# First experts' results added into the node rows in memory, one scatter at a time; the merge reduced to a plain norm; expert weights requested during the gates

## Chip, cores, metric

One Trainium2 chip, one of its cores. The metric is the device time of one execution in microseconds. Three runs of the kernel before gave 4375.1, 4379.49 and 4379.93 us; the median, 4379.49 us, is what the change is measured against.

## What is computed

Four residual blocks in a row on 6250 nodes of 256 features: an edge-conditioned graph layer, a top-2 mixture of experts, a weighted graph convolution with a two-layer head, and a top-1 mixture of experts. Everything is fp32 for the result.

```
x = x + _L0_gnn_ref(_layernorm(x), edge_index, edge_attr_64, ...)
x = x + _L0_ffn_ref(_layernorm(x)[None], ...)[0]     # 8 experts, hidden 512, sum of the two best
x = x + _L1_gnn_ref(_layernorm(x), edge_index, edge_weight, ...)
x = x + _L1_ffn_ref(_layernorm(x)[None], ...)[0]     # 8 experts, hidden 1024, the best one
```

In the first expert layer a node's two experts are summed without a weight: `out = einsum('ted,te->td', y, mf)` with `mf` a 0/1 mask.

## The kernel before

The nodes are 49 tiles of 128 rows. The program is a row of stages, each a block of five engine programs that ends in a barrier (`Core.clear`), so nothing of one stage overlaps the next. The stages that the change touches, with their places in the trace:

- **First gate** (`gate_dispatch`, name g0, 1579 to 1783 us). SP loads a tile of x1 (L742), DVE normalizes it (L820), TensorE transposes it and computes 8 scores, DVE picks the two best experts of seven tiles at a time (`select`), and POOL scatters each normalized row to its two experts' regions of `xs` (L949, 98 scatters, then 8 blank ones at L954). ACT starts with the square root for the norm (L864), then writes the code of each row (L872) and copies the rows for the second expert (L874). A row's code is where its result shall go.
- **First experts** (`experts`, name x0, 1783 to 2257 us). 106 chunks of 128 rows, all of one expert each. TensorE transposes (L2218), multiplies up (L2231) and down (L2241); DVE adds the bias into `y`, which has two buffers (L2316); POOL scatters `y` by the code to `ys` (L2285) and after each one issues one small scatter of sorted edges (`Spread.step`, L2026), which belongs to the next graph layer. Node degrees are computed beside it (`Degrees`). `ys` has a slot of its own for each of a node's two results, so no two scatters write the same row.
- **Merge** (`rows_pass`, name m0, 2257 to 2353 us). In seven groups of seven tiles: load x1 (L253) and both results (L256), add them (L282, L292), store the sum as x2 (L331), layer norm statistics (L301, L308), square root on ACT (L342), scale (L311, L314), normalized rows into `agg` (L324) and out to y2 (L346).
- **Second gate** (g1, 3589 to 3945 us). As the first, with a hidden layer of 1024 on TensorE in front of the scores. TensorE sets its pace.

Both gates fetch the weights of the experts that come after them with `Prefetch`: its `start` puts the loads on SP (L973), ahead of the gate's own loads since both are programs of the same block, and its `finish` lets ACT wait for all of them:

```
@block.scalar
def _(act):
    act.wait_ge(self.sem, 16 * len(self.items))
```

This program of ACT is placed ahead of the gate's ACT program, so the square root at L864 comes behind the wait. In the experts POOL's program reads, for chunk n in buffer u:

```
pool.wait_ge(out_done, n + 1)
if old(n, 2):
    pool.wait_ge(stored[u], (n // 2) * 16)
pool.indirect_dma_start(out=ys, ..., in_=y[:, u], in_offset=None).then_inc(stored[u], 16)
```

Of the kernel before, what the change touches and what calls it, by code (L numbers as in the profile page):

```python
# [7 lines left out]
FP32 = mybir.dt.float32  # L8
# [75 lines left out]
XS_ROWS = (NULL + 1) * P  # L84
HELD = 4 * GROUP
PIECES_OF = 6


def static(t):
# [567 lines left out]


@phase
def gate_dispatch(c, name, x_in, mv, eps, ident, consts, wg, bg_row, top, chunks, xs, rows_id, expert, starts, w1=None, b1=None, beside=None):  # L660

    nc = c.nc
    E = EXPERTS
# [5 lines left out]
    with ExitStack() as ctx:  # L669
# [45 lines left out]
        placed = c.sem(name + "_placed")  # L715
        tailed = c.sem(name + "_tailed")
        blanked = c.sem(name + "_blanked")
        nulled = c.sem(name + "_nulled")
        filled = c.sem(name + "_filled")
        passed = c.sem(name + "_passed")  # L720
        per = 16 * GROUP * top
        block = ctx.enter_context(nc.Block())
        if beside is not None:
            beside(block)

        def own_rows(t):
            return rows[:, t % HELD, 0, D:2 * D] if whole else x[:, t % SLOT]

        def steps(body):
            for t in range(TILES + 4 + PIECES_OF):  # L730
                body(At(t, t % SLOT, None, TILES), t)

        @block.sync
        def _(sp):
            def body(at, s):
                if now := at(0):
                    t, v, i = now
                    if whole and t >= HELD and t % GROUP == 0:
                        sp.wait_ge(gone[t // GROUP % 4], (t // HELD) * per)
                    if t >= SLOT:  # L740
                        sp.wait_ge(normed, t - (SLOT - 1))
                    sp.dma_start(own_rows(t), tile_rows(x_in, t)).then_inc(loaded[v], 16)  # L742
            steps(body)
            sp.wait_ge(nulled, 1)
            sp.dma_start(xs[NULL * P:XS_ROWS, :], blank[:]).then_inc(filled, 16)
            sp.wait_ge(filled, 16)

        @block.vector
        def _(dve):
# [112 lines left out]
        @block.scalar  # L862
        def _(act):
            nc.scalar.activation(sd[:], mv[:, :, 1], ACT.Sqrt, bias=eps[:, 0:1]).then_inc(root, 1)  # L864
            act.wait_ge(blanked, 1)

            def body(at, s):
                if now := at(2):
                    t, v, i = now
                    act.wait_ge(normed, t + 1)  # L870
                    act.sem_inc(passed, 1)
                    last = nc.scalar.activation(rows[:, t % HELD, :, code], rows_id[:, t], ACT.Copy)  # L872
                    if top > 1:
# [12 lines left out]
                g, piece = divmod(s - 4 - GROUP, GROUP)  # L886
                if whole and s >= 4 + GROUP and g < GROUPS and piece == 0:
                    act.wait_ge(shifted, g + 1)
                    act.sem_inc(passed, 1)
                    nc.scalar.activation(probs[:, 1], probs[:, 0], ACT.Exp).then_inc(raised, 1)  # L890
            steps(body)

        @block.tensor
        def _(pe):
# [1240 lines left out]


@phase
def experts(c, name, xs, ys, chunks, expert, starts, ident, hid, w1, b1, w2, b2, beside=None, slots=None, degrees=None, units=None):

# [10 lines left out]
    with ExitStack() as ctx:  # L2150
# [125 lines left out]
        if addressed:  # L2276
            @block.gpsimd
            def _(pool):
                def body(n, u):
                    pool.wait_ge(out_done, n + 1)  # L2280
                    pool.sem_inc(passed, 1)  # L2281
                    if old(n, 2):
                        pool.wait_ge(stored[u], (n // 2) * 16)
                        pool.sem_inc(passed, 1)  # L2284
                    pool.indirect_dma_start(out=ys, out_offset=bass.IndirectOffsetOnAxis(ap=rows_at[:, n:n + 1], axis=0),  # L2285
                                            in_=y[:, u], in_offset=None).then_inc(stored[u], 16)
                    if units is not None:
                        units.step(pool, n)
                for n in range(chunks):
                    body(n, n % 2)  # L2290
                if units is not None:
                    units.finish(pool)
                for v in range(2):
                    pool.wait_ge(stored[v], 16 * (chunks // 2))

        @block.vector
        def _(dve):
            def body(s, u):
# [26 lines left out]
                if runs(s) and addressed:  # L2325
                    dve.wait_ge(loaded[u], (s // 2) * 16 + 16)
                    code = x[:, u, width - 4:width - 3]
                    if whole:
                        if old(s, 2):
                            dve.wait_ge(out_done, s - 1)  # L2330
                        nc.vector.tensor_copy(kept[:, u], x[:, u, D:])
                    nc.vector.tensor_scalar(rows_at[:, bass.ds(s, 1)], code, slots[:, bass.ds(s, 1)], None, ALU.max).then_inc(noted, 1)
                if degrees is not None and runs(s):
                    degrees.vector_slot(dve, s, u)
            if degrees is not None:
# [21 lines left out]
def const_arrays():  # L2357
# [13 lines left out]
        "steps": np.arange(STEPS1, dtype=f)[None, :],  # L2371
        "node_ids": np.arange(NODES_PAD, dtype=np.int16)[None, :],
        "iota": np.arange(UNITS * P, dtype=f)[None, :],
        "rows_id": (CHUNKS0 * P + np.arange(TOP0)[None, None, :] * NODES_PAD + np.arange(TILES)[None, :, None] * P + q[:, None, None]).astype(f),
        "rows_code": (CHUNKS1 * P + np.arange(TILES)[None, :, None] * P + q[:, None, None]).astype(f),
        "regions": np.broadcast_to(np.arange(EXPERTS, dtype=f)[None, :] * REGION, (P, EXPERTS)).copy(),
        "slots": (np.arange(CHUNKS0)[None, :] * P + q[:, None]).astype(f),
# [14 lines left out]
def all_rows(b):  # L2392
    e, n = b.shape
    return b.rearrange("(o e) n -> o e n", o=1).broadcast_to([P, e, n])


def program(nc, a, out):
    with ExitStack() as ctx:
        c = Core(nc, ctx)
        rows = {k: c.dram(k, [NODES_PAD, D], FP32) for k in ("xn0", "x1", "x2", "y2", "x3")}  # L2400
        ids_src = c.dram("ids_src", [EDGES_PAD], BF16)
        rec0 = c.dram("rec0", [EDGES_PAD, REC0], I32)
        rec1 = c.dram("rec1", [REC1_ROWS, REC1], I32)
# [4 lines left out]
        ys = [c.dram("ys0", [CHUNKS0 * P + TOP0 * NODES_PAD, D], FP32)]  # L2408

        ident = c.sb(ctx, "ident", [P, P], FP32)  # L2410
        eps = c.sb(ctx, "eps", [P, 1], FP32)
# [67 lines left out]
        with ExitStack() as ctx_f:  # L2479
# [7 lines left out]
            fetch = Prefetch(c, "l0x", [(w1[:, :, k * HID0:(k + 1) * HID0], w1_by_k[k]) for k in range(KD)]  # L2487
                             + [(w1[:, :, KD * HID0:], a["b1_experts"]), (deg[:], deg_in),
                                (w2[:], a["L0_ffn_W2"].rearrange("e (k p) n -> p e k n", p=P)), (b2[:], all_rows(a["L0_ffn_b2"]))])
            gate_dispatch(c, "g0", rows["x1"], mv, eps, ident, consts, wg0, bg0, TOP0, CHUNKS0, xs[0], rows_id, expert, starts,  # L2490
                          beside=fetch.both)
            degrees = Degrees(c, ctx_f, deg, dinv, dinv_row, ident, iota)
            experts(c, "x0", xs[0], ys[0], CHUNKS0, expert, starts, ident, HID0, w1, None, w2, b2, slots=slots, degrees=degrees,
                    units=Spread(scatter, "x0u", CHUNKS0 // UNITS))

        w1 = c.sb(ctx, "w1_1", [P, KD, HID1], FP32)
        b1 = c.sb(ctx, "b1_1", [P, HID1 // P], FP32)
# [1 line left out]
        bg = c.sb(ctx, "bg1", [P, EXPERTS], FP32)  # L2499
        with ExitStack() as ctx_g:  # L2500
            agg = c.sb(ctx_g, "agg2", [P, KD, NODES_PAD], FP32)
            in_order = [ys[0][CHUNKS0 * P + k * NODES_PAD:CHUNKS0 * P + (k + 1) * NODES_PAD, :] for k in range(TOP0)]
            rows_pass(c, "m0", rows["x1"], in_order, None, TOP0, x_out=rows["x2"], norm=(eps, dinv, rows["y2"], None, None, agg), in_order=True,
                      beside=lambda b: scatter.part(b, "m0", SORTS))
            w = {k: c.sb(ctx_g, "s" + k, [P, KD, D], FP32) for k in ("W", "W1", "W2")}
            v = {k: c.sb(ctx_g, "s" + k, [P, KD], FP32) for k in ("b", "b1")}
            b2 = c.sb(ctx_g, "sb2", [P, D], FP32)
# [6 lines left out]
            second_graph(c, "o1", rows["x2"], agg, dinv_b, w["W"], v["b"], w["W1"], v["b1"], w["W2"], b2, ident, mv, rows["x3"])  # L2514

        with ExitStack() as ctx_f:
            expert = c.sb(ctx_f, "expert1", [1, CHUNKS1], I32)
# [5 lines left out]
            fetch = Prefetch(c, "l1x", [(w2[:], a["L1_ffn_Wd"].rearrange("e (k p) n -> p e k n", p=P)), (b2[:], all_rows(a["L1_ffn_bd"]))])  # L2523
            gate_dispatch(c, "g1", rows["x3"], mv, eps, ident, consts, wg, bg, TOP1, CHUNKS1, xs[1], rows_code, expert, starts, w1, b1,
                          beside=fetch.both)
            experts(c, "x1", xs[1], out, CHUNKS1, expert, starts, ident, HID1, w1, b1, w2, b2, slots=slots)


# [30 lines left out]
```

## Time and profile before

| what | value |
|---|---|
| median of three runs | 4379.49 us (4375.1 to 4379.93) |
| profiled execution, its own time | 4371.08 us |
| its span | 4369.3 us |
| TensorE busy | 3288.5 us, 75% |
| DVE busy | 2390.8 us, 55% |
| POOL busy | 2279.7 us, 52% |
| ACT busy | 897.2 us, 21% |
| memory traffic over the span | 485.07 MB, mean 111 GB/s |
| mean granted TensorE clock | 0.85 of full speed |

The busy shares are means over stages with different limits, and since each stage ends in a barrier, each has to be read by itself: which engine or queue is busy without a gap there, and what the first instruction of the stage waited for. Start times count from the start of the span.

### The profile page before, as it was taken

The numbers are of one execution on the slowest core, as the hardware profiler recorded it, in microseconds if no ns is written. First come the engines' busy times: TensorE is split into PE (matmuls) and PEld (weight loads), VectorE is DVE, ScalarE is ACT, GpSimd is POOL, SyncE is SP. The second block draws the span as 40 slices with busy tenths as digits, with TensorE's granted clock in tenths as the row PEclk, the third lists the DMA queues.
The fourth block names the chain that finished last, engine by engine and source line by source line (L and its number), as shares of the span: only waits on it lengthen the run. The fifth ranks groups of instructions, "written<-read, shape, count | busy, mean of one in ns | idle before, by whom it ended". The sixth has DMA issues, their size and how long they took to land. (4 is left out here: it accounts for less than half of the span.)

```text
span 4369.3 us, 77162 instructions
## 1 busy us (share of the span) xinstructions
PE 3288.5 (75%) x18935; PEld 2532.3 (58%) x18936; DVE 2390.8 (55%) x5998; ACT 897.2 (21%) x2636; POOL 2279.7 (52%) x2253
## 2 busy tenths in 40 slices
PE   5378788888887966699951666666666678988999
PEld 5245455555554555699941444444444478987998
DVE  6678787878886355477764444444444361221222
ACT  0123232323232231122210000000000024432332
POOL 0177777777776527444442777777777500121111
PEclk9689898989998975799975777777777699988999
DMA  2644554544444174222247333333333442122221
GB/s 99 206 125 129 128 134 128 134 127 132 130 129 124 54 225 140 64 63 63 64 146 258 106 106 106 106 106 106 106 106 106 87 153 86 57 87 60 56 55 45
DMA packets 447827, 485.07 MB, mean 111 GB/s; under 512 B 184329, under 2 KB 360506, under 8 KB 446842
## 3 DMA queue, kind: packets, MB, share of 16 engines
q0 software_dynamic: 106192, 274.75, 21.3%
q1 hardware_dynamic: 234224, 127.92, 11.3%
q10 hardware_dynamic: 107194, 79.88, 6.2%
q8 instruction: 92, 1.51, 0.1%
q14 instruction: 125, 1.02, 0.1%
HBM read 388.51 MB, written 93.76 MB: 110 GB/s over the span
## 5 line engine op out<-in xcount | busy, mean ns | idle before, releaser
L1760 POOL DMA_INDIRECT e_rows<-xn,e_rec x832 | 907.6, 1091 | 481.4 <-DMA e_rec<-rec 251.0
L1841 PE MATMUL e_pa<-e_rows,e_pick 128*128 x1928 | 712.6, 528 | 516.2 <-DVE e_pick L1785 498.1
L1760 POOL DMA_INDIRECT e_rows<-y,e_rec x868 | 823.0, 948 | 355.8 <-issue 204.4
L1841 PEld LDWEIGHTS e_pa<-e_rows,e_pick 128*128 128x128 f32 x1928 | 466.1, 261 | 762.2 <-issue 689.0
L1841 PE MATMUL e_pa<-e_msg,e_pick 128*128 128x256 f32 x1856 | 580.4, 439 | 203.7 <-DVE e_msg L1781 196.3
L1841 PEld LDWEIGHTS e_pa<-e_msg,e_pick 128*128 128x128 f32 x1856 | 345.4, 207 | 413.3 <-DVE e_msg L1781 237.7
L1785 DVE TENSOR_SCALAR e_pick<-node_ids,e_rec 128x128 f32 x964 | 295.3, 373 | 456.1 <-SPq L1716 233.8
L949 POOL DMA_INDIRECT xs<-g_rows,g_place x147 | 141.5, 963 | 514.4 <-DVE g_place L798 400.7
L2241 PE MATMUL x_po<-w,x_ht 128*128 x1744 | 403.1, 379 | 0.0
L1538 ACT ACTIVATE so_pick_lo<-iota,so_minus_lo 128x128 bf16<-128x128 f32 x832 | 249.8, 387 | 612.3 <-PE so_py L1553 432.6
L1830 PE MATMUL e_pe<-w_edge,e_attr 64*128 64x256 f32 x1856 | 354.1, 461 | 2.1 <-DVE so_moved L1087 2.1
L2241 PEld LDWEIGHTS x_po<-w,x_ht 128*128 128x128 f32 x1744 | 319.1, 190 | 36.7
L1781 DVE TENSOR_TENSOR e_msg<-e_rows,e_pe 128x512 f32<-128x512 f32 x464 | 315.9, 681 | 20.5 <-PE e_pe L1830 19.7
L1793 DVE TENSOR_TENSOR agg<-agg,e_pa 128x256 f32 x482 | 201.5, 418 | 200.1 <-PE e_pa L1841 198.3
L2316 DVE TENSOR_TENSOR x_y<-x_po,b 128x256 f32<-128x256 f32 x162 | 68.8, 425 | 409.1 <-PE x_po L2241 409.1
L609 ACT ACTIVATE o_h<-o_pb,o_b_both 128x128 f32<-128x128 f32 x98 | 30.6, 364 | 1205.2 <-PE o_pb L645 1205.2
L1793 DVE TENSOR_TENSOR agg_t<-agg_t,e_pa 128x256 f32 x464 | 194.7, 420 | 147.7 <-PE e_pa L1841 143.5
L2285 POOL DMA_INDIRECT out<-x_y,x_rows_at x56 | 53.7, 959 | 370.9 <-DVE x_y L2321 364.3
L1830 PEld LDWEIGHTS e_pe<-w_edge,e_attr 64*128 64x128 f32 x1856 | 151.1, 199 | 151.8 <-issue 138.6
L1778 DVE TENSOR_TENSOR e_pick<-node_ids,e_rec 128x256 f32 x464 | 196.4, 423 | 61.0 <-issue 31.1
L2285 POOL DMA_INDIRECT ys<-x_y,x_rows_at x106 | 102.9, 971 | 219.9 <-DVE x_y L2316 212.7
L2231 PE MATMUL x_ph<-x_xt,w 128*128 128x128 f32 x1792 | 211.7, 277 | 0.0
(305 smaller groups left out, 4825.6 us busy)
## 6 DMA issues: line engine op xcount, KB each, us to landing
e_attr<-in_attr_pairs ACTq DMA_DIRECT2D x464, 64.0 KB
x_x<-xs SPq DMA_DIRECT2D x56, 258.0 KB, 3.0
e_rows<-y,e_rec POOLq DMA_INDIRECT x868
x_x<-xs SPq DMA_DIRECT2D x106, 130.0 KB
so_ids<-ids_src ACTq DMA_DIRECT2D x64, 208.0 KB
e_rows<-xn,e_rec POOLq DMA_INDIRECT x832
m_r<-ys SPq DMA_DIRECT2D x14, 896.0 KB, 14.7
w<-in_L_ffn_Wd SPq DMA_DIRECT2D x1, 8192.0 KB
```

The costliest lines, as they stand in the source:

```text
L949: pool.indirect_dma_start(out=xs, out_offset=bass.IndirectOffsetOnAxis(ap=place[:, t, k:k + 1], axis=0), in_=rows[:, t % HELD, k], in_offs ...
L1538: last = nc.scalar.activation(self.pick_lo[:, v, j], self.consts["iota"][:, 0:P], ACT.Abs, bias=self.minus_lo[:, h, a:a + 1])
L1760: pool.indirect_dma_start(out=rows[:, u, k], out_offset=None, in_=table, in_offset=bass.IndirectOffsetOnAxis(ap=rb[:, u, k, row_word:row_w ...
L1778: nc.vector.tensor_tensor(pick[:, u % 2], node_ids[:, bass.ds(shift, P)].unsqueeze(1).broadcast_to([P, PAIR, P]), ids[:, :, 1].bitcast(FP3 ...
L1781: nc.vector.tensor_tensor(msg[:, u % 2], rows[:, bass.ds(slot, 1)].rearrange("p o k d -> p (o k) d"), pe_edge[u % 2][:, :, 0:D], ALU.mult) ...
L1785: last = nc.vector.tensor_scalar(pick[:, u % 2, k], node_ids[:, bass.ds(shift, P)], ids[:, k, 0:1].bitcast(FP32), ids[:, k, 2:3].bitcast(F ...
L1793: nc.vector.tensor_tensor(at_tile, at_tile, pa[u % 2][:, 0:D].rearrange("p (k n) -> p k n", k=KD), ALU.add).then_inc(added, 1)
L1830: last = nc.tensor.matmul(pe_edge[u % 2][:, k, 0:D], at[q, u], w_edge[q], start=True, stop=True)
L1841: last = nc.tensor.matmul(pa[u % 2][:, 0:D], pick[:, u % 2, k], moving, start=k == 0, stop=k == PAIR - 1)
L2231: last = nc.tensor.matmul(ph[v][b][:, m % 4], w, x_t[:, v, k], start=k == 0, stop=k == KD - 1)
L2241: last = nc.tensor.matmul(po[v][:, 0:D], h_t[:, v, m], w2[:, bass.ds(e, 1), m].rearrange("p o n -> p (o n)"), start=m == 0, stop=m == kh - 1)
L2285: pool.indirect_dma_start(out=ys, out_offset=bass.IndirectOffsetOnAxis(ap=rows_at[:, n:n + 1], axis=0), in_=y[:, u], in_offset=None).then_ ...
```

## The change

Three things change together.

- The results of the first experts are no longer written to `ys`. The scatter adds them into the rows of x1 in memory (`compute_op=ALU.add`). Since two scatters may now meet in a row, each one waits until the one before it has landed. `x1` gets 256 spare rows ahead of the node rows, into which the padding rows of the chunks are added; the first gate fills them with zeros.
- m0 reads x1 alone, stores no x2, and does the norm only.
- `Prefetch` goes from both gates. The weights are issued by ACT in the gate's own loop, from step 8 on one every third step (`LATE = 8`), and ACT waits for them after its last step. The first gate has 13 such loads (w1 in two halves, b1, w2 by expert, b2, the degree input), the second 9. In the second the 8 MB of w2 go by expert, too.

```diff
-        if beside is not None:
-            beside(block)
...
             sp.dma_start(xs[NULL * P:XS_ROWS, :], blank[:]).then_inc(filled, 16)
-            sp.wait_ge(filled, 16)
+            if spare is not None:
+                for k in range(SPARE // P):
+                    sp.dma_start(spare[k * P:(k + 1) * P, :], blank[:, 0:D]).then_inc(filled, 16)
+            sp.wait_ge(filled, 16 if spare is None else 16 + 16 * (SPARE // P))
...
+                n, rest = divmod(s - LATE, 3)
+                if n >= 0 and not rest and n < len(late):
+                    act.dma_start(*late[n]).then_inc(fetched, 16)
             steps(body)
+            act.wait_ge(fetched, 16 * len(late))
...
                         pool.wait_ge(stored[u], (n // 2) * 16)
                         pool.sem_inc(passed, 1)
+                    if accumulate and n:
+                        pool.wait_ge(stored[1 - u], (n + 1) // 2 * 16)
+                        pool.sem_inc(passed, 1)
                     pool.indirect_dma_start(out=ys, out_offset=bass.IndirectOffsetOnAxis(ap=rows_at[:, n:n + 1], axis=0),
-                                            in_=y[:, u], in_offset=None).then_inc(stored[u], 16)
+                                            in_=y[:, u], in_offset=None, compute_op=ALU.add if accumulate else ALU.bypass).then_inc(stored[u], 16)
...
-            rows_pass(c, "m0", rows["x1"], in_order, None, TOP0, x_out=rows["x2"], norm=(eps, dinv, rows["y2"], None, None, agg), in_order=True,
-                      beside=lambda b: scatter.part(b, "m0", SORTS))
+            rows_pass(c, "m0", rows["x1"], norm=(eps, dinv, rows["y2"], None, None, agg), beside=lambda b: scatter.part(b, "m0", SORTS))
```

SP at the start of the first gate (w_0, b_0 and deg are what the experts need, g_x the gate's tiles), before:

```order
L973 DMA w_0<-in_L_ffn_W 128x8x512 x2
L973 DMA w_0<-in_b_experts 128x8x4
L973 DMA deg<-deg_in 128x7632
L973 DMA w_0<-in_L_ffn_W 128x32x256
L973 DMA b_0<-in_L_ffn_b 128x2048
L733 UNCONDITIONAL_BRANCH
L742 DMA g_x<-x 128x256 x4
```

and now:

```order
L396 UNCONDITIONAL_BRANCH
L733 UNCONDITIONAL_BRANCH [waits barrier_Pool_Activation_PE_DVE_SP_release]
L742 DMA g_x<-x 128x256 x4
L742 DMA g_x<-x 128x256 [waits ln0_normed] x45
L745 DMA xs<-g_blank 128x260 [waits e0_got_at4]
```

The six weight loads are gone from SP, and the gate's tiles are its first loads after the barrier.

ACT in the first gate now, around the first of the 13 loads (the two activations are those of one tile):

```order
L875 ACTIVATE g_rows<-rows_id 128x2
L877 ACTIVATE g_rows<-g_rows 128x256
L896 DMA w_0<-in_L_ffn_W 128x8x512
L875 ACTIVATE g_rows<-rows_id 128x2
L877 ACTIVATE g_rows<-g_rows 128x256
```

The load stands behind the activations of the seventh tile; the others follow at every third tile.

DVE in the merge, one of seven groups before:

```order
L282 TENSOR_TENSOR m_r<-m_r 128x1792
L292 TENSOR_TENSOR m_z<-m_r,m_x 128x1792
L301 BN_STATS m_st<-m_z 128x6 x7
L308 BN_AGGR m_mv<-m_st 128x2 x7
L311 RECIPROCAL m_rs<-m_sd 128x7
L314 TENSOR_TENSOR m_rs<-m_rs,dinv 128x7
L324 TENSOR_SCALAR agg<-m_z,m_mv,m_rs 128x2x128 x7
```

and now:

```order
L303 BN_STATS m_st<-m_x 128x6 x7
L310 BN_AGGR m_mv<-m_st 128x2 x7
L313 RECIPROCAL m_rs<-m_sd 128x7
L316 TENSOR_TENSOR m_rs<-m_rs,dinv 128x7
L326 TENSOR_SCALAR agg<-m_x,m_mv,m_rs 128x2x128 x7
```

The two additions of a group are gone, and the norm reads the loaded rows.

## Rows read from the trace of the kernel before

**Rows 1.** Busy time by stretch: us, PE, PEld, DVE, ACT, POOL busy, PEclk, DMA share, GB/s.

```profile
1579.00:1612.00 33.00, 0.00 (x0) 0.00 (x0) 1.49 (x6) 0.34 (x1) 0.00 (x0) 0.50 1.00 362
1612.00:1637.50 25.50, 23.80 (x106) 20.68 (x106) 17.61 (x72) 8.46 (x34) 0.02 (x1) 0.50 0.29 83
1637.50:1783.00 145.50, 68.30 (x302) 61.03 (x300) 57.39 (x266) 16.52 (x65) 102.08 (x106) 0.50 0.38 125
1786.00:2240.00 454.00, 453.54 (x3587) 426.65 (x3588) 332.11 (x739) 120.93 (x425) 217.19 (x208) 0.99 0.21 62
2257.00:2353.00 96.00, 0.00 (x0) 0.00 (x0) 68.03 (x175) 2.11 (x7) 24.32 (x21) 0.50 1.01 336
3618.00:3946.00 328.00, 292.56 (x2562) 291.88 (x2562) 81.78 (x371) 135.86 (x463) 54.74 (x57) 0.92 0.19 66
```

**Rows 2.** Waits of ACT at the start of both gates: us, times, longest.

```profile
ACT g_sd L864 <- DMA b<-in_L_ffn_b: 39.8, 1, 39.8
...
ACT g_sd L864 <- DMA b<-in_L_ffn_bd: 36.1, 1, 36.1
```

**Rows 3.** Timeline, both gates: SP's first loads, DVE's last setup and first rows.

```profile
1579.34 1.02 SPq L973 DMA_DIRECT2D w<-in_L_ffn_W  x2
...
1580.45 0.11 DVE L809 COPY g_carry<-regions 128x8 f32<-128x8 f32 x1
1612.06 0.73 DVE L820 TENSOR_SCALAR g_rows<-g_x,mv,g_rs 128x256 f32<-128x256 f32 x2
...
3589.65 0.38 SPq L973 DMA_DIRECT2D w<-in_L_ffn_Wd  x1
...
3617.69 0.73 DVE L820 TENSOR_SCALAR g_rows<-g_rows,mv,g_rs 128x256 f32<-128x256 f32 x2
```

**Rows 4.** The gates' tile loads, by line: us from issue to landing.

```profile
DMA to landing us min/median/max: 1.9/2.0/8.1
```

**Rows 5.** Timeline of POOL in the first gate: first and last of 106 scatters.

```profile
1637.48 0.96 POOL L949 DMA_INDIRECT xs<-g_rows,g_place  x1 [71.27 <-DVE g_scores L832]
...
1770.60 0.96 POOL L954 DMA_INDIRECT xs<-g_blank,g_tail  x1 [0.30 <-issue]
```

**Rows 6.** Timeline of the merge: one group, the last product, the next stage's first load.

```profile
2257.17 0.39 SPq L253 DMA_DIRECT2D m_x<-x  x1
...
2272.10 2.39 DVE L301 BATCH_NORM_STATS2 m_st<-m_z 128x6 f32<-128x256 f32 x7
...
2276.01 2.37 DVE L324 TENSOR_SCALAR agg<-m_z,m_mv,m_rs 128x256 f32<-128x256 f32 x7
...
2345.32 2.35 DVE L324 TENSOR_SCALAR agg<-m_z,m_mv,m_rs 128x256 f32<-128x256 f32 x7
...
2353.33 1.39 SPq L973 DMA_DIRECT2D sW<-in_L_gnn_W  x3
```

**Rows 7.** The first experts' scatter, by line: duration ns, first and last start; landing.

```profile
L2285 POOL DMA_INDIRECT ys<-x_y,x_rows_at x106: 956/958/1492, 1797.5 to 2244.5; - x106
...
DMA to landing us min/median/max: 2.4/2.6/2.9
```

**Rows 8.** Timeline of POOL, one chunk of the first experts.

```profile
2002.91 0.96 POOL L2285 DMA_INDIRECT ys<-x_y,x_rows_at  x1 [1.77 <-DVE x_y L2316]
2004.17 1.01 POOL L2026 DMA_INDIRECT rec<-sorted,dest  x1 [0.30 <-issue]
2007.18 0.96 POOL L2285 DMA_INDIRECT ys<-x_y,x_rows_at  x1 [2.00 <-DVE x_y L2316]
```

**Rows 9.** Chain that ended last: last scatter of the last stage, from its waits.

```profile
4360.44 0.02 POOLq L2281
4360.46 0.08 issue
4360.54 0.02 POOLq L2284
4360.55 0.76 issue
4361.31 0.96 POOL out L2285
```

**Rows 10.** DMA issues (KB each, us to landing) and the scatters' queue.

```profile
q0 software_dynamic: 106192, 274.75, 21.3%
...
o_x<-x SPq DMA_DIRECT2D x49, 128.0 KB, 2.1
x<-o_y SPq DMA_DIRECT2D x49, 128.0 KB, 1.7
```

More of the change, by code:

```diff
@@ L86 @@
 PIECES_OF = 6
+LATE = 8
+SPARE = 2 * P
 def static(t):
@@ L659, in gate_dispatch @@
 @phase
-def gate_dispatch(c, name, x_in, mv, eps, ident, consts, wg, bg_row, top, chunks, xs, rows_id, expert, starts, w1=None, b1=None, beside=None):
+def gate_dispatch(c, name, x_in, mv, eps, ident, consts, wg, bg_row, top, chunks, xs, rows_id, expert, starts, w1=None, b1=None, late=(), spare=None):
     nc = c.nc
@@ L717, in gate_dispatch @@
         blanked = c.sem(name + "_blanked")
+        fetched = c.sem(name + "_fetched")
         nulled = c.sem(name + "_nulled")
@@ L2137, in experts @@
 @phase
-def experts(c, name, xs, ys, chunks, expert, starts, ident, hid, w1, b1, w2, b2, beside=None, slots=None, degrees=None, units=None):
+def experts(c, name, xs, ys, chunks, expert, starts, ident, hid, w1, b1, w2, b2, beside=None, slots=None, degrees=None, units=None, accumulate=False):
     nc = c.nc
@@ L2331, in body @@
                         nc.vector.tensor_copy(kept[:, u], x[:, u, D:])
-                    nc.vector.tensor_scalar(rows_at[:, bass.ds(s, 1)], code, slots[:, bass.ds(s, 1)], None, ALU.max).then_inc(noted, 1)
+                    nc.vector.tensor_scalar(rows_at[:, bass.ds(s, 1)], code, slots[:, u:u + 1] if accumulate else slots[:, bass.ds(s, 1)], None, ALU.max).then_inc(noted, 1)
                 if degrees is not None and runs(s):
@@ L2373, in const_arrays @@
         "iota": np.arange(UNITS * P, dtype=f)[None, :],
-        "rows_id": (CHUNKS0 * P + np.arange(TOP0)[None, None, :] * NODES_PAD + np.arange(TILES)[None, :, None] * P + q[:, None, None]).astype(f),
+        "rows_id": (SPARE + 0 * np.arange(TOP0)[None, None, :] + np.arange(TILES)[None, :, None] * P + q[:, None, None]).astype(f),
         "rows_code": (CHUNKS1 * P + np.arange(TILES)[None, :, None] * P + q[:, None, None]).astype(f),
@@ L2399, in program @@
         c = Core(nc, ctx)
-        rows = {k: c.dram(k, [NODES_PAD, D], FP32) for k in ("xn0", "x1", "x2", "y2", "x3")}
+        rows = {k: c.dram(k, [NODES_PAD, D], FP32) for k in ("xn0", "y2", "x3")}
         ids_src = c.dram("ids_src", [EDGES_PAD], BF16)
@@ L2407, in program @@
         xs = [c.dram("xs0", [XS_ROWS, ADDRESSED], FP32), c.dram("xs1", [XS_ROWS, WHOLE], FP32)]
-        ys = [c.dram("ys0", [CHUNKS0 * P + TOP0 * NODES_PAD, D], FP32)]
+        x1_table = c.dram("x1", [SPARE + NODES_PAD, D], FP32)
+        rows["x1"] = x1_table[SPARE:, :]
         ident = c.sb(ctx, "ident", [P, P], FP32)
@@ L2486, in program @@
             w1_by_k = a["L0_ffn_W1"].rearrange("e (k p) n -> k p e n", p=P)
-            fetch = Prefetch(c, "l0x", [(w1[:, :, k * HID0:(k + 1) * HID0], w1_by_k[k]) for k in range(KD)]
-                             + [(w1[:, :, KD * HID0:], a["b1_experts"]), (deg[:], deg_in),
-                                (w2[:], a["L0_ffn_W2"].rearrange("e (k p) n -> p e k n", p=P)), (b2[:], all_rows(a["L0_ffn_b2"]))])
+            late = ([(w1[:, :, k * HID0:(k + 1) * HID0], w1_by_k[k]) for k in range(KD)] + [(w1[:, :, KD * HID0:], a["b1_experts"])]
+                    + [(w2[:, e], a["L0_ffn_W2"][e].rearrange("(k p) n -> p k n", p=P)) for e in range(EXPERTS)]
+                    + [(b2[:], all_rows(a["L0_ffn_b2"])), (deg[:], deg_in)])
             gate_dispatch(c, "g0", rows["x1"], mv, eps, ident, consts, wg0, bg0, TOP0, CHUNKS0, xs[0], rows_id, expert, starts,
-                          beside=fetch.both)
+                          late=late, spare=x1_table[0:SPARE, :])
             degrees = Degrees(c, ctx_f, deg, dinv, dinv_row, ident, iota)
-            experts(c, "x0", xs[0], ys[0], CHUNKS0, expert, starts, ident, HID0, w1, None, w2, b2, slots=slots, degrees=degrees,
-                    units=Spread(scatter, "x0u", CHUNKS0 // UNITS))
+            experts(c, "x0", xs[0], x1_table, CHUNKS0, expert, starts, ident, HID0, w1, None, w2, b2, slots=slots, degrees=degrees,
+                    units=Spread(scatter, "x0u", CHUNKS0 // UNITS), accumulate=True)
         w1 = c.sb(ctx, "w1_1", [P, KD, HID1], FP32)
@@ L2501, in program @@
             agg = c.sb(ctx_g, "agg2", [P, KD, NODES_PAD], FP32)
-            in_order = [ys[0][CHUNKS0 * P + k * NODES_PAD:CHUNKS0 * P + (k + 1) * NODES_PAD, :] for k in range(TOP0)]
-            rows_pass(c, "m0", rows["x1"], in_order, None, TOP0, x_out=rows["x2"], norm=(eps, dinv, rows["y2"], None, None, agg), in_order=True,
-                      beside=lambda b: scatter.part(b, "m0", SORTS))
+            rows_pass(c, "m0", rows["x1"], norm=(eps, dinv, rows["y2"], None, None, agg), beside=lambda b: scatter.part(b, "m0", SORTS))
             w = {k: c.sb(ctx_g, "s" + k, [P, KD, D], FP32) for k in ("W", "W1", "W2")}
@@ L2513, in program @@
             aggregate_edges(c, "e1", rows["y2"], rec1, REC1, BLOCKS1, STEPS1, tab[1], node_ids, agg, beside=fetch.both)
-            second_graph(c, "o1", rows["x2"], agg, dinv_b, w["W"], v["b"], w["W1"], v["b1"], w["W2"], b2, ident, mv, rows["x3"])
+            second_graph(c, "o1", rows["x1"], agg, dinv_b, w["W"], v["b"], w["W1"], v["b1"], w["W2"], b2, ident, mv, rows["x3"])
         with ExitStack() as ctx_f:
@@ L2522, in program @@
             load_all(c, "code", [(rows_code[:], a["rows_code"])])
-            fetch = Prefetch(c, "l1x", [(w2[:], a["L1_ffn_Wd"].rearrange("e (k p) n -> p e k n", p=P)), (b2[:], all_rows(a["L1_ffn_bd"]))])
+            late = ([(w2[:, e], a["L1_ffn_Wd"][e].rearrange("(k p) n -> p k n", p=P)) for e in range(EXPERTS)]
+                    + [(b2[:], all_rows(a["L1_ffn_bd"]))])
             gate_dispatch(c, "g1", rows["x3"], mv, eps, ident, consts, wg, bg, TOP1, CHUNKS1, xs[1], rows_code, expert, starts, w1, b1,
-                          beside=fetch.both)
+                          late=late)
             experts(c, "x1", xs[1], out, CHUNKS1, expert, starts, ident, HID1, w1, b1, w2, b2, slots=slots)
```

## The prediction

> **What bounds the kernel now.** I read the busy time by stretch first, cut at the barriers, because every stage has its own limit, then for each touched stage the waits and the timeline of its first and last instructions, and for the scatters their landing times.
>
> The first gate opens with a stretch of 33 us in which no engine computes and the DMA engines are full (share 1.00, 362 GB/s) [rows 1]. ACT's square root waits 39.8 us there for the last expert weights; the second gate opens with the same wait, 36.1 us [rows 2], counted from ACT's last work in the stage before. After its opening the first gate is POOL's: 106 scatters from 1637.48 to 1770.60, one every 1.27 us, and behind the first of them nothing but issue gaps [rows 5]. The second gate is TensorE's (292.56 of 328 us) [rows 1]. The first experts are TensorE's, too: busy 453.54 of 454 us at a granted clock of 0.99, which is the 2.4 GHz level [rows 1]. The merge is the DMA engines': share 1.01 at 336 GB/s for 96 us, DVE busy 68.03 [rows 1].
>
> **The parts.** The sum is made against the profiled execution, 4371.08 us (span 4369.3). It lies 8.4 us under the median of the runs, 4379.49; I subtract from the median.
>
> *First gate.* SP's first load goes out at 1579.34, and DVE has its setup done at 1580.56 (1580.45 + 0.11) [rows 3]. A tile lands 2.0 us after its issue [rows 4], so the first rows can be normalized at 1581.4 where they were at 1612.06 [rows 3]: 30.7 us sooner. The first placed group moves with them, and then POOL's fixed row of 106 scatters, which sets the end. What stands against it: the weights are still the same bytes, about 33 us x 362 GB/s = 11.9 MB with the first tiles [rows 1], and now travel beside the tiles and scatters. The stage moved 11.9 + 25.5 x 0.083 + 145.5 x 0.125, 32 MB in all; over 174 us that is 186 GB/s, half of the 362 that the DMA engines reached. ACT issues the 13 loads, and POOL waits for ACT's row codes, but ACT is busy only 8.46 of 25.5 us [rows 1], the first load stands behind the seventh tile, and POOL takes 14 x 1.27 = 17.7 us per group of seven tiles where TensorE and DVE need about 14, so the lead grows. I take **-28 us** (bounds -31 for no collision, -20 if the loads halve the pace until POOL's first scatter, some 10 us).
>
> *Second gate.* First load at 3589.65, plus 2.0, is 3591.7 against 3617.69 [rows 3, 4]: 26.0 us sooner. ACT's nine loads go beside 292 us of TensorE work, with ACT busy 136 of 328 us [rows 1]. I take **-25 us** (-27 to -18).
>
> *Merge.* Gone are two of three loads, the x2 store and two additions. What is left of a group on DVE runs from 2272.10 to 2278.38 (2276.01 + 2.37), 6.3 us [rows 6]; seven are 44 us. The first load is 896 KB: 2.0 us as for a tile plus 0.92 MB / 362 GB/s = 2.5 us, so DVE starts at 2257.17 + 4.5. From the last product's end, 2347.67, to the next stage is 5.7 us [rows 6]. Together 2257.2 + 4.5 + 44 + 5.7 = 2311.4 against 2353.33: -42. A group then moves 1.83 MB in 6.3 us, 290 GB/s, under the 336 seen [rows 1] but not far; I take **-40 us** (-43 to -34). DVE is late next there. POOL's 21 small scatters (24.32 us busy) [rows 1] stay under it.
>
> *First experts.* Here a wait is added. Now one scatter starts every (2244.5 - 1797.5) / 105 = 4.26 us [rows 7], because TensorE delivers so. It lands 2.6 us after its start (2.4 to 2.9) [rows 7], inside the period, and the small scatter, which POOL has issued by 2.3 us after the start [rows 8], lies in the same gap, so it costs nothing. With the change scatter n+1 starts when n has landed plus POOL's way from a passed wait to the scatter: 4360.54 to 4361.31, 0.77 us [rows 9], say 0.80. So the period is the larger of 4.26 and L + 0.80, where L is the landing time of an adding scatter, and the cover is gone above L = 3.46. Behind that wait stand POOL's small scatters, then DVE, which needs `y` back after two chunks, then TensorE.
>
> The trace shows no adding scatter, so L is bounded. From below 2.6, if reading the destination overlaps the rest; a gain is excluded, since TensorE has no gap to give. From above a load and then the scatter: 2.1 us for 128 KB from memory [rows 10] plus 2.6 = 4.7. Between them: the part of a load that a store lacks, 2.1 - 1.7 = 0.4 [rows 10], plus the packets once more. The scatters' queue spends 0.213 x 16 x 4369 us on 274.75 MB [rows 10], 54 engine-us per MB, and 0.131 MB on 16 engines is 0.44 us. That makes L = 2.6 + 0.4 + 0.44 = 3.44, period 4.24: just under the 4.26 that TensorE takes. I take this value, because it counts both added things once and no completion twice. On the edge the spread of the landings (2.4 to 2.9) counts one way only; I put 0.1 us x 106 = **+10 us** (0 to +131: 4.7 + 0.80 - 4.26 = 1.24 us per chunk).
>
> The row has one read stream, from the buffer. The Trainium skill (Collectives: The Full Stack, section "The bandwidth ceiling: the fold count and why AG ≠ RS ≠ AR") says that an add in the DMA path needs two source reads, with two read descriptors per piece, and that it is these and not the adding that halves the rate. By that rule alone, which doubles the packets and adds no latency, L would be 3.04 and the term 0; no run here shows it yet.
>
> The two zero stores of 128 KB go behind SP's last tile load, with some 80 us of POOL's scatters to hide in: nothing. SP's own queue loses six loads in g0 and 14 in m0. The other stages keep their work.
>
> Sum: -28 - 25 - 40 + 10 = -83; 4379.5 - 83 = **4296 us**.
>
> **The rivals.**
> *A: forecast*, L below 3.7, a term of 0 to 27: 4287 to 4314, and 4270 with all gains at their ends (-101) and read against the profiled execution.
> *B: the adding scatter costs more*, L from 3.7 to 4.3, for instance because POOL's 0.96 us of descriptor work grows by half as well (3.44 + 0.48 = 3.9). 4.0 gives 4.8 per chunk, +57: 4343; 4.3 gives +89: 4376. For: the margin is 0.02 us. Against: the plain landing is so steady (2.4 to 2.9) that queueing plays no part yet.
> *C: slower.* The add reads the destination fully before it writes, and each scatter pays both ways: L = 4.7, period 5.5, +131: 4379.5 - 93 + 131 = 4418. It decides from 93 / 106 = 0.88 us over the period, L above 4.34; TensorE then idles a sixth of the stage. For: a row must be read before it can be written, and the serial wait shows all of it. Against: 128 rows on 16 engines can have their reads in flight together.
> *D: the late weights only move the wait.* If tiles and scatters queue behind the weights, the gates' 53 us stay and only the merge gains: 4379.5 - 40 + 10 = 4350. For: the opening shows the DMA engines full at 362 GB/s for 33 us [rows 1]. Against: the gates' means are half of that. By the Trainium skill (DMA: Bandwidth & Descriptors, section "Issuing engines are not separate DMA queues") the loads of ACT interleave with those of SP and POOL on the same 16 engines, whoever issues them.
>
> **Chances.** A 50, B 25, C 17, D 8 in 100. About 0.2%, 9 us, is what a measurement here can tell from no change, so faster means under 4371 and slower over 4388. A, D and nearly all of B are faster: 79 in 100. The upper edge of B and the lowest of C lie within: 4. The rest of C is slower: 17. The range runs from 4270 (A with every gain at its end) to 4375 (B to its end); it leaves out C and a little of B. A's own range is 4270 to 4325.
>
> **What would show it.** Right, if DVE's first rows come some 2 us after the gates' barriers, POOL's first scatter near 1609, the merge takes about 55 us with DVE and not the DMA share at its limit, and the scatters of the experts land in 3.0 to 3.7 us at a period of 4.3 to 4.4. Wrong, if the landing is above 4 us and DVE or TensorE wait in the experts for the scatter, or if POOL's scatters in the first gate grow beyond 1.27 us each while weights travel.

## The result, and the profile after

The changed kernel takes 4337.16 us (median of four runs, 4334.6 to 4339.98) beside 4377.3 us for the kernel before on the same chip: a ratio of 0.9913, 95% interval [0.9894, 0.9932]. That is 40 us faster where 83 were forecast; the time lies inside the range and close to rival B's 4343. The profiled execution has a span of 4335.9 us.

Cut at SP's first load of each stage (span times of before and after, us), the 33.4 us between the spans come out like this (the second experts, behind these stages, differ by 0.1):

| stage | before | after | difference | forecast |
|---|---|---|---|---|
| up to the first gate | 1579.34 | 1583.27 | +3.9 | 0 |
| first gate | 204.49 | 175.05 | -29.4 | -28 |
| first experts | 473.34 | 524.65 | **+51.3** | **+10** |
| merge | 96.16 | 59.97 | -36.2 | -40 |
| second graph layer | 1236.32 | 1239.09 | +2.8 | 0 |
| second gate | 357.03 | 331.15 | -25.9 | -25 |

Three of the four terms came within 4 us. The fourth, the adding scatters, came out five times as large. Busy time by stretch after (columns as in [rows 1]: us, PE, PEld, DVE, ACT, POOL, PEclk, DMA share, GB/s); the stretches are the first gate's opening, the inside of the first experts, the merge, the second gate:

```profile
1583.00:1609.00 26.00, 21.09 (x93) 18.13 (x94) 16.43 (x63) 7.88 (x31) 0.00 (x0) 0.50 0.79 259
...
1800.00:2240.00 440.00, 418.53 (x3162) 380.80 (x3161) 288.68 (x650) 106.32 (x372) 256.22 (x185) 1.00 0.34 57
2283.00:2343.00 60.00, 0.00 (x0) 0.00 (x0) 39.45 (x161) 2.11 (x7) 20.45 (x21) 0.50 0.77 216
3582.00:3910.00 328.00, 292.85 (x2562) 291.98 (x2562) 83.88 (x377) 136.16 (x463) 54.76 (x57) 0.92 0.29 96
```

Against [rows 1]: TensorE works from the first gate's opening on; the merge needs 60 us with its DMA share at 0.77 and no longer at 1.01; and in the first experts TensorE, which had no gap, now stands idle for 21.5 of 440 us although its clock is full. The idle time alone understates the loss: TensorE gets through 3162 matmuls in these 440 us where it had 3587 in 454 [rows 1], 9% fewer per us. The waits in that stage (us, times, longest), the last line SP's own:

```profile
POOL x L2295 <- DMA x<-x_y,x_rows_at: 159.4, 96, 2.1
DVE x_y L2326 <- DMA x<-x_y,x_rows_at: 146.4, 95, 2.9
...
PE x_px L2225 <- DMA x_x<-xs: 18.0, 54, 0.7
```

```profile
SPq L2213 <- DVE x_rows_at L2342: 322.8, 97, 4.8
```

POOL and DVE wait for the landing of a scatter, chunk after chunk, and TensorE behind them: the wait named for it is for the load of a chunk (`x_x`), SP issues that load only after DVE's `x_rows_at`, and this comes behind DVE's `x_y`. The scatter's own line (ns min/median/max, first and last start), to be held against [rows 7]:

```profile
L2295 POOL DMA_INDIRECT x<-x_y,x_rows_at x106: 1562/1601/2043, 1771.6 to 2270.4; - x106
```

The period is (2270.4 - 1771.6) / 105 = 4.75 us where it was 4.26, and 105 x 0.49 = 51 us is the whole loss of the stage. POOL's part of one scatter has gone from 0.96 to 1.60 us. One chunk on the timeline (start, duration, idle before):

```profile
2000.72 1.60 POOL L2295 DMA_INDIRECT x<-x_y,x_rows_at  x1 [1.74 <-DMA x<-x_y,x_rows_at]
...
2004.95 0.42 DVE L2326 TENSOR_TENSOR x_y<-x_po,b 128x256 f32<-128x256 f32 x1 [1.54 <-DMA x<-x_y,x_rows_at]
...
2005.61 1.60 POOL L2295 DMA_INDIRECT x<-x_y,x_rows_at  x1 [1.69 <-DMA x<-x_y,x_rows_at]
```

DVE's `x_y` and POOL's next scatter are let go by the same landing; POOL starts 0.66 us after DVE does. When the scatter landed is on record in add_only (below), which has the same scatters:

```profile
L2298 POOL DMA_INDIRECT x<-x_y,x_rows_at x106: 1562/1602/2037, 1801.5 to 2297.5; - x106
...
DMA to landing us min/median/max: 3.6/3.9/4.4
```

Its period is (2297.5 - 1801.5) / 105 = 4.72, so POOL's way from the landing to the next scatter is 0.82. In the changed kernel's own trace the last of a scatter's 16 completions comes 3.93 us after its start in the mean: 1.60 on POOL and 2.33 behind it, and again 0.82 to the next scatter. Before, the 2.6 us [rows 7] were 0.96 and 1.64.

### The profile page after: what moved, and what is told of

It is laid out like the page before. It is cut to its first block and busy times, and to the rows that moved or that the text cites. A ratio compares the mean times of both kernels' runs of the same rounds, so it can differ in the third digit from the quotient of the medians.

```text
span 4335.9 us, 77211 instructions
## 1 busy us (share of the span) xinstructions
PE 3319.8 (77%) x18935; PEld 2540.7 (59%) x18936; DVE 2360.3 (54%) x5984; ACT 898.4 (21%) x2636; POOL 2354.2 (54%) x2253
## 3 DMA queue, kind: packets, MB, share of 16 engines
q0 software_dynamic: 116368, 274.75, 23.2%
q8 instruction: 92, 1.51, 0.1%
## 5 line engine op out<-in xcount | busy, mean ns | idle before, releaser
L2295 POOL DMA_INDIRECT x<-x_y,x_rows_at x106 | 171.4, 1617 | 201.9 <-DMA x<-x_y,x_rows_at 169.8
```

## The experiments

Theory S: the loss lies wholly in the adding scatters standing one behind the other; what the gates and the merge give is unaffected by it. Rivals: the wait alone costs it (W), or the adding alone (T).

**late_only.** Late weights as in the change; scatter to `ys` and full merge as before.

```diff
-            experts(c, "x0", xs[0], x1_table, CHUNKS0, ..., accumulate=True)
+            experts(c, "x0", xs[0], ys[0], CHUNKS0, ...)
```

> The late weights of both gates alone; scatter, merge and x2 as before. In the changed kernel's trace the first gate is 29.4 us shorter and the second 25.9 us. Theory S (the loss of the change lies wholly in the serial adding scatters): both gains stay, the first experts go back to 473 us and the merge to 96 us, so 4377 - 55 = 4322 us, faster than the changed kernel. Rival: part of the gates' gain came from elsewhere, or the late loads leave something behind that the experts pay: over 4335 us.

Measured: 4323.35 us, 0.9868 [0.9849, 0.9888]. The gates' part is 55 us, and the change as a whole, with more in it, is slower than this part alone. In its trace the gates are 30.2 and 26.3 us shorter than before, and the first experts are back at 472.4 us; the merge, at 101.6, came out 5.5 us longer than before, the cause of which isn't known.

**add_only.** Adding scatter and plain norm as in the change; `Prefetch` kept in both gates.

```diff
-                          late=late, spare=x1_table[0:SPARE, :])
+                          beside=fetch.both, spare=x1_table[0:SPARE, :])
```

> The adding scatter and the plain norm alone, weights fetched at the start of the gates as before. Theory S: the first experts stay at about 525 us (+51), the merge at 60 us (-36), so 4377 + 15 = 4392 us, slower than before. Rival (the late loads make the experts slow): the experts near 473 us and the whole near 4341 us.

Measured: 4390.25 us, 1.0034 [1.0023, 1.0045]. By itself this part is a loss: the first experts take 522.3 us and the merge 59.1, so the merge doesn't pay for the scatters. -54.7 for the one part and +12.2 for the other make -42.5, and the change measured -40.1: the parts add up.

**wait_plain.** The change with every wait in place, but plain writes; the node rows are overwritten, so the addition is left out.

```diff
-  in_=y[:, u], in_offset=None, compute_op=ALU.add if accumulate else ALU.bypass)
+  in_=y[:, u], in_offset=None, compute_op=ALU.bypass)
```

> The changed kernel with plain writes in place of adds, into the same rows and with the same wait for the scatter before; what is left out is the addition, so the node rows hold the last expert's result alone. Theory S: a plain scatter lands in 2.6 us, plus 0.7 to 0.8 to the next start is 3.4, under TensorE's 4.26, so the wait costs nothing and the whole is 4337 - 51 = 4286 us. Rival W (waiting for every scatter costs by itself, whatever the scatter does): the period stays near 4.7 us and the whole near 4337 us.

Measured: 4282.68 us, 0.9784 [0.9763, 0.9804]. Rival W falls: the serial wait costs nothing where a scatter lands within the period.

**add_own_rows.** Adding scatters, each into rows of its own and without the wait; the merge of the results into the node rows is left out.

```diff
-                    if accumulate and n:
-                        pool.wait_ge(stored[1 - u], (n + 1) // 2 * 16)
-                        pool.sem_inc(passed, 1)
```

> The changed kernel with adding scatters into a table where every result has a row of its own, as before, and so without the wait for the scatter before; what is left out is the merge of the results into the node rows. Theory S: POOL needs 1.6 + 0.3 + 1.1 + 0.3 = 3.3 us per chunk, the landing of 4.0 us is hidden in two buffers (8.5 us), so the period is 4.26 again and the whole 4286 us. Rival T (the longer descriptor work and the doubled reads slow the loads of the chunks or DVE, wait or no wait): the period stays over 4.5 us and the whole over 4310 us.

Measured: 4287.19 us, 0.9791 [0.9773, 0.9809]. Rival T falls too. The line of the scatter in the two runs:

```profile
L2295 POOL DMA_INDIRECT x<-x_y,x_rows_at x106: 954/1517/1759, 1769.6 to 2217.4; - x106
```

```profile
L2292 POOL DMA_INDIRECT ys<-x_y,x_rows_at x106: 1567/1766/2077, 1769.2 to 2216.9; - x106
```

The period is (2217.4 - 1769.6) / 105 = 4.26 in both. The wait makes the landing part of the period, and only the adding scatter's landing is too long for it: both are needed. The last run changes two things, the rows and the wait; wait_at_change, below, tells them apart.

The first of these lines (plain writes) raised a doubt about why an adding scatter takes POOL 1.60 us: here plain ones take 1.5 us, too. Theory K: the 1.60 us are the plain 0.96 and a wait for DVE, whose comparison `dg_node` lies under each scatter of the changed kernel.

**degrees_first.** The change, with DVE's two comparisons moved ahead of the bias addition.

```diff
                     nc.vector.tensor_copy(x_t[:, u], px[u][:]).then_inc(x_copied, 1)
+                if degrees is not None and runs(s):
+                    degrees.vector_slot(dve, s, u)
...
                 if degrees is not None and runs(s):
-                    degrees.vector_slot(dve, s, u)
+                    degrees.vector_weigh(dve, s, u)
```

(`vector_slot` now ends after `dg_node`; `vector_weigh` is its rest, `dg_weighted`.)

> The changed kernel, but DVE makes its two degree comparisons ahead of the bias addition and not behind it, so that they no longer run under POOL's scatter. If an adding scatter takes POOL 1.57 to 1.60 us whatever DVE does (its last three take 1.567 with DVE nearly idle), the landing stays at 4.0 us, the period at 4.7, the time between 4330 and 4342. Rival K: the 1.60 us are the plain 0.96 us and 0.64 us of waiting for DVE's comparison, which lies under it in every chunk; then the scatter takes 0.96 here, lands 3.4 us after its start, the period is 4.26 and the time 4287.

Measured: 4378.1 us, 0.9999 [0.999, 1.0009]: 41 us slower than the change, which neither side expected. Its last chunk with node degrees and the next, on the timeline:

```profile
2296.45 0.78 DVE L2099 TENSOR_TENSOR dg_weighted<-dg_tile,deg 128x1200 bf16<-128x1200 bf16 x1
2296.61 2.07 POOL L2300 DMA_INDIRECT x<-x_y,x_rows_at  x1 [1.50 <-DMA x<-x_y,x_rows_at]
...
2301.72 1.57 POOL L2300 DMA_INDIRECT x<-x_y,x_rows_at  x1 [1.76 <-DMA x<-x_y,x_rows_at]
```

K falls. An adding scatter takes 1.57 us (second POOL row) with no DVE instruction under way as it starts. What DVE adds is another thing: here `dg_weighted` runs already when the scatter starts, ends 0.62 us into it (2296.45 + 0.78 - 2296.61), and the scatter takes 0.50 longer. In the changed kernel the instruction under way at the start is `dg_tile`, which ends 0.16 us into the scatter and costs 0.03. The 0.46 us more on POOL moved the period to (2310.8 - 1772.2) / 105 = 5.13, 0.38 more, and 105 x 0.38 = 40 us is the difference of the two kernels. So the run missed as a test of the forecast time, but it doubles the disputed cost: POOL's part of a serial scatter goes nearly whole into the time.

**half_rows.** The change, but a scatter adds only 64 of its 128 rows; the other results are left out.

```diff
-  ap=rows_at[:, n:n + 1], axis=0), in_=y[:, u], ...
+  ap=rows_at[0:64, n:n + 1], axis=0), in_=y[0:64, u], ...
```

> The changed kernel, but each of the experts' scatters adds only the first 64 of its 128 rows (the other results are left out). If the price goes by row (POOL's work and the packets), the scatter takes POOL 0.8 to 1.0 us and lands some 3.0 us after its start, and the period falls to TensorE's 4.26: 4287 us. If the price is one of latency (read, then write, per scatter), POOL's time is nearly 1.5, the landing 3.8 or more, the period 4.5 or more, the time above 4310.

Measured: 4288.32 us (one run). The scatter's line, its last three on the timeline, and the queue (packets, MB, share of 16 engines):

```profile
L2295 POOL DMA_INDIRECT x<-x_y,x_rows_at x106: 1428/1774/2004, 1772.5 to 2222.2; - x106
```

```profile
2214.12 1.78 POOL L2295 DMA_INDIRECT x<-x_y,x_rows_at  x1 [1.22 <-DMA x<-x_y,x_rows_at]
...
2218.32 1.43 POOL L2295 DMA_INDIRECT x<-x_y,x_rows_at  x1 [1.13 <-DMA x<-x_y,x_rows_at]
...
2222.20 1.44 POOL L2295 DMA_INDIRECT x<-x_y,x_rows_at  x1 [1.16 <-DMA x<-x_y,x_rows_at]
```

```profile
q0 software_dynamic: 109584, 267.80, 22.3%
```

Half the rows save POOL only 0.14 of 1.57 us (1.43 in the last two): its price is mostly one per scatter, as the second reading had it. What comes behind POOL does fall: the scatters start (2222.2 - 1772.5) / 105 = 4.28 us apart in the mean; less 0.82 for POOL's way this puts the landing at 3.46 us, and less 1.77 for POOL's part it leaves 1.7 us where the whole scatter has 2.33. So the landing and POOL's way together are down at TensorE's 4.26, and the loss is gone: the time is the one that the first reading forecast, but POOL's part goes with the second.

**wait_at_change.** All of the change; the wait for the scatter before stands only where the expert changes. Chunks of one expert never share a node, so only their padding rows could meet, and these alternate between two sets of spare rows.

```diff
-                        pool.wait_ge(stored[1 - u], (n + 1) // 2 * 16)
+                        full = (n + 1) // 2 * 16
+                        if n < 3:
+                            pool.wait_ge(stored[1 - u], full)
+                        else:
+                            pool.wait_ge(stored[1 - u], full - 16 + ((numbers[n] - numbers[n - 1] + 7) & 8) * 2)
```

(`numbers[n]` is the expert of chunk n, read from the table that TensorE uses, too.)

> All of the change stays; a scatter waits for the one before only where the expert changes (chunks of one expert never share a node, and the padding rows alternate between two sets of spare rows). If the loss lies in waiting for each landing (theory S), at most 7 full waits of some 0.5 us and the first three chunks are left, the scatters start 4.26 us apart as TensorE delivers, and the time is 4337 - 105 x (4.75 - 4.26) = 4286 us, ratio 0.979. If adds into shared rows are slow by themselves (the run with own rows didn't have shared ones), the period stays above 4.5 us and the time above 4315.

Measured: 4287.3 us, 0.979 [0.9775, 0.9806], within 1.5 us of the 4286 expected, and the fastest of the kernels here that leave nothing out. The scatter's line, and the inside of the stage (columns as above):

```profile
L2303 POOL DMA_INDIRECT x<-x_y,x_rows_at x106: 1567/1904/2029, 1772.3 to 2221.3; - x106
```

```profile
1800.00:2200.00 400.00, 399.89 (x3179) 375.85 (x3178) 288.66 (x653) 106.73 (x375) 266.73 (x188) 1.00 0.43 63
```

The scatters are dearer than in the change (1.90 us on POOL) and TensorE has not a gap: what a scatter costs counts only while the next one waits for it.

**weights_first.** late_only, but SP issues the weights ahead of the tiles as before the change; only ACT's wait for them stands at the end of its program.

```diff
         def _(sp):
+            for item in late:
+                sp.dma_start(*item).then_inc(fetched, 16)
...
-                n, rest = divmod(s - LATE, 3)
-                if n >= 0 and not rest and n < len(late):
-                    act.dma_start(*late[n]).then_inc(fetched, 16)
```

> Late weights alone (the run of 4323 us: scatter and merge as before), but SP issues the weights ahead of the gate's tiles as before the change, and only ACT's wait for them stands at the end of its program. If the order on SP's queue holds the tiles back, DVE's first rows come 25 to 30 us after the barrier as before and the time is 4368 to 4380. If ACT's wait ahead of the square root was the whole cost, the time is 4323 to 4330.

Measured: 4378.95 us, 1.0006 [0.9997, 1.0015]: no gain at all.

```profile
1583.28 0.34 ACT L870 ACTIVATE g_sd<-mv,eps 128x49 f32<-128x49 f32 x1 [8.01 <-PEq L143]
...
1602.97 22.23 SPq L745 DMA_DIRECT2D g_x<-x  x13
1615.62 0.73 DVE L826 TENSOR_SCALAR g_rows<-g_x,mv,g_rs 128x256 f32<-128x256 f32 x2 [30.64 <-DMA g_x<-x]
```

ACT's square root is done at once, and DVE still waits 30.64 us, now by name for the tile behind the weights on SP's queue. Its first rows come 32.4 us after SP's first load at 1583.25, a little over the 25 to 30 expected and as late as before (1612.06 - 1579.34 = 32.7 us [rows 3]). The wait of 39.8 us that the profile showed at ACT [rows 2] hid another behind it that ends as late.

**gate_burst.** late_only, but ACT issues all the loads at the gate's first step.

```diff
-                n, rest = divmod(s - LATE, 3)
-                if n >= 0 and not rest and n < len(late):
-                    act.dma_start(*late[n]).then_inc(fetched, 16)
+                if s == 0:
+                    for item in late:
+                        act.dma_start(*item).then_inc(fetched, 16)
```

> Late weights alone (the run of 4323 us: scatter and merge as before), but ACT issues all the loads at the gate's first step, 13 and 9 of them, and waits for them at its end. SP's tiles are first on their own queue, which the run with the weights ahead of them on SP's queue showed to be what counts there. If that alone makes the gain, it is nearly all kept: tiles and weights share the 16 DMA engines for some 35 us, which costs between 2 and 12 us a gate; 4327 to 4345 us. Rival D: tiles queue behind weights on the same engines, whoever issues them; then the first rows come some 25 us late in both gates as in that run, and the time is 4370 to 4380.

Measured: 4341.23 us, 0.9925 [0.9908, 0.9941], within the expected span but not for its reason. DVE's first rows come at 1585.74, 2.1 us after SP's first load at 1583.66, and the first gate is only 4.5 us longer than in late_only (178.83 against 174.30): tiles and weights share the DMA engines, and rival D falls. The thirteen issues hold ACT there, too, from 1584.89 to 1610.38; it costs little because POOL's first scatter needs a whole group of tiles and came 28.5 us after SP's first load in the changed kernel anyway (1611.81 - 1583.27), against 31.1 here (1614.77). The second gate is 25 us longer (355.79 against 330.75). Its start:

```profile
3568.53 5.11 SPq L742 DMA_DIRECT2D g_rows<-x  x8
...
3569.90 19.54 ACTq L896 DMA_DIRECT2D w<-in_L_ffn_Wd  x8
...
3589.47 2.65 ACTq L896 DMA_DIRECT2D b<-in_L_ffn_bd  x1
3592.26 0.32 ACT L875 ACTIVATE g_rows<-rows_code 128x1 f32<-128x1 f32 x2 [23.37 <-issue]
```

Nine issues hold ACT for 22 us, so its work on the rows starts 23.7 us after SP's first load, where in the changed kernel it starts 2.6 us after it (3584.62 against 3582.03), and TensorE, which needs its activations, waits. Spread over the loop, each issue takes 0.35 to 0.64 us; in the burst it is 2.4 on average (19.54 for 8), and why is not shown. It is the issuing engine that the spreading spares.

## Why the prediction failed, point by point

- **First gate, -28: right** (-29.4). SP's first load is at 1583.27, DVE's first rows at 1585.48, POOL's first scatter at 1611.81, its last at 1745.34: still 1.27 us apart, so weights and scatters don't collide.
- **Second gate, -25: right** (-25.9).
- **Merge, -40: right within its bounds** (-36.2). DVE starts 5.4 us after the first load instead of 4.5, and the groups follow each other by (2331.08 - 2288.35) / 6 = 7.1 us on average (first statistics of the first group to those of the seventh) instead of 6.3, of which the late loads of the third and fourth are 2.28 + 1.66 us:

```profile
2288.35 2.38 DVE L303 BATCH_NORM_STATS2 m_st<-m_x 128x6 f32<-128x256 f32 x7 [19.41 <-DMA m_x<-x]
...
2303.07 2.38 DVE L303 BATCH_NORM_STATS2 m_st<-m_x 128x6 f32<-128x256 f32 x7 [2.28 <-DMA m_x<-x]
...
2311.40 2.39 DVE L303 BATCH_NORM_STATS2 m_st<-m_x 128x6 f32<-128x256 f32 x7 [1.66 <-DMA m_x<-x]
```

- **First experts, +10: the step that failed** (+51.3). The mechanism was the forecast's: period = the larger of 4.26 and landing plus POOL's way. The term that failed is L, the landing of an adding scatter: 3.44 forecast, 3.93 measured. Part by part:

| part of the period | forecast | measured |
|---|---|---|
| POOL's part of the scatter | 0.96 | 1.60 |
| behind POOL, until landed | 1.64 + 0.84 | 2.33 |
| POOL's way to the next scatter | 0.80 | 0.82 |
| sum, against TensorE's 4.26 | 4.24 | 4.75 |

POOL's way was right, and behind POOL 0.69 us came on top where 0.4 + 0.44 had been added. That these are close is partly luck: half the rows take 0.6 us away behind POOL (half_rows), more than half of the 0.44 that was to go with the rows, and the packets grew otherwise than assumed (next point). Missing is POOL: the forecast doubled the packets of the transfer and let POOL, which issues them, keep its 0.96 us, where it takes 0.64 more. Rival B named just that ("POOL's 0.96 us of descriptor work grows by half as well"), with a landing of 3.9, and got 25 in 100; what POOL does in the time is not shown. The landing lies between the forecast's two signs, 3.0 to 3.7 for right and above 4 for wrong; the waits of DVE and TensorE are those of the second. The margin of 0.02 us under the edge was too thin to carry a forecast.
- **The rule of the Trainium skill** (Collectives: The Full Stack, section "The bandwidth ceiling: the fold count and why AG ≠ RS ≠ AR"), stated there for the reduce step of a collective, that an add needs two source reads gave by the prediction's estimate a landing of 3.04 and a term of 0. The 3.93 us don't agree with it as a full price. The queue's packets rose from 106192 [rows 10] to 116368, 96 per scatter, with the same 274.75 MB; wait_plain has 106192 again, and half_rows 64 fewer per scatter with half the rows. So an adding scatter seems to have 128 packets, one per row, and the plain one 32: fourfold, not twofold.
- **Rival C falls** (a landing above 4.34 didn't come). **Rival D falls**: the gates' gain is there, and gate_burst shows tiles landing beside the weights. This agrees with the Trainium skill (DMA: Bandwidth & Descriptors, section "Issuing engines are not separate DMA queues") that loads of several engines interleave. The 22 us for which ACT was held by its own issues come on top of that.
- **Zero stores, +0: right**, as far as the first gate's total shows it.
- **The chances.** Two figures don't come out of the working: A's term at a landing of 3.7 is 106 x (3.7 + 0.80 - 4.26) = 25 us and not 27, and 4325 as A's upper end is added up nowhere. Neither decides anything. The 4337 us lie in the range only because it took in B.

Not settled: why an adding scatter costs POOL 0.61 us more than a plain one (1.57 against 0.95 undisturbed) when half the rows save only 0.14.

## What to carry to other kernels

A transfer that waits for the one before it puts its whole length on the path: the issuing engine's part, the transfer and the way back from the wait; each has to be priced for the new kind of transfer, and a sum that ends within a few per cent of the edge is no forecast of zero. Look for what makes the order needed and wait only there: here the wait mattered only where the expert changes, and that gave back the 50 us. Weights that nobody needs yet belong behind the work's own loads, issued a few at a time by an engine that has slack between them.

## What the hardware showed that was not expected

An indirect scatter is longer on POOL when a DVE instruction that works in SBUF alone is under way as it starts, be it one with two inputs or the copy `x_w_own`. With an input in PSUM (`x_y`) the scatter takes its usual time. From the timelines of four kernels, times from the scatter's start:

| kernel, scatter at | DVE instruction under way ends after | undisturbed | took | longer by |
|---|---|---|---|---|
| after, 2000.72 | `dg_tile`, 0.16 us | 1.57 | 1.60 | 0.03 |
| wait_at_change, 2214.17 | `dg_weighted`, 0.46 us | 1.57 | 1.90 | 0.33 |
| degrees_first, 2296.61 | `dg_weighted`, 0.62 us | 1.57 | 2.07 | 0.50 |
| wait_plain, 2210.28 | `dg_weighted`, 0.69 us | 0.95 | 1.51 | 0.56 |
| wait_at_change, 2099.30 | `x_w_own` (one input), 0.48 us | 1.57 | 1.93 | 0.36 |
| after, 1804.70 | `x_y` (one input in PSUM), 0.42 us | 1.57 | 1.57 | 0 |

```profile
2213.85 0.78 DVE L2094 TENSOR_TENSOR dg_weighted<-dg_tile,deg 128x1200 bf16<-128x1200 bf16 x1
2214.17 1.90 POOL L2303 DMA_INDIRECT x<-x_y,x_rows_at  x1 [1.09 <-DMA x<-x_y,x_rows_at]
...
2218.11 1.57 POOL L2303 DMA_INDIRECT x<-x_y,x_rows_at  x1 [0.76 <-DMA x<-x_y,x_rows_at]
```

```profile
2099.10 0.68 DVE L2323 COPY x_w_own<-w 128x1028 f32 x1
...
2099.30 1.93 POOL L2303 DMA_INDIRECT x<-x_y,x_rows_at  x1 [1.67 <-DMA x<-x_y,x_rows_at]
```

```profile
1804.70 0.42 DVE L2326 TENSOR_TENSOR x_y<-x_po,b 128x256 f32<-128x256 f32 x1 [0.93 <-PE x_po L2248]
1804.70 1.57 POOL L2295 DMA_INDIRECT x<-x_y,x_rows_at  x1 [1.15 <-DMA x<-x_y,x_rows_at]
```

In the first five rows the scatter loses all but 0.12 to 0.13 us of what the DVE instruction still has to run. A DVE instruction that starts just after the scatter doesn't hold it up: in the changed kernel `dg_node` starts 0.08 us after it and runs 0.69 us. One that starts later can lie beside a longer scatter, which this table doesn't cover: in add_own_rows two scatters at whose start `dg_node` has only 0.10 us to go take 1.65 and 1.77 us, with the copy `x_w_own` starting 0.73 and 1.00 us into them.

```profile
1863.51 1.65 POOL L2292 DMA_INDIRECT ys<-x_y,x_rows_at  x1 [1.21 <-DVE x_y L2323]
...
1864.24 0.82 DVE L2312 COPY x_w_own<-w 128x1028 f32 x1
...
1867.78 1.77 POOL L2292 DMA_INDIRECT ys<-x_y,x_rows_at  x1 [1.34 <-DVE x_y L2323]
...
1868.78 0.70 DVE L2312 COPY x_w_own<-w 128x1028 f32 x1 [0.18 <-issue]
```

The Trainium skill (SBUF — State Buffer, section "Who interferes with whom") says that DVE and GpSimd share one pair of ports, that this pair is an exclusive lock for which the order of issue decides who waits, and that a DVE instruction with two SBUF inputs contends with a GpSimd instruction that reads SBUF. The rows of two-input instructions agree, with POOL reading its row indices as the likely contender, which no run here singles out. They don't show a scatter that holds the pair to its end: `dg_node` runs 0.69 us under it, as long as ahead of it in the kernel before (0.68). Why the copy does the same is not shown. In the kernel before, the scatter starts 0.08 us before `dg_node` ends, so its 0.96 us [rows 7] were undisturbed. In wait_plain one wait more in POOL's program starts it 0.1 us later, with `dg_weighted` under way, and it takes 1.51: an order of 0.1 us that nothing in the code holds.
